# A bidirectional Mamba block with FFN on 8 cores: delta tiles kept on chip, one store and one broadcast load per tile, weights in six early pieces

## What was changed

- Every tile's replicated delta has its own place in SBUF (`REP` by sequence and tile); no load waits for decays any more.
- `delta_rows` and `c_rows` are laid out in HBM so that one 512 KB broadcast load with 4 KB rows replaces four loads of 128 KB with 1 KB rows.
- Each delta tile is stored for itself, right after its softplus; before, some were grouped in pairs and all waited for the product delta * u and the mark.
- The mark in delta goes. The border columns of the decay buffers are zeroed once, and ACT writes 255 columns beside them; the backward units lie one element further.
- The FFN weights are loaded in six pieces: w1 and w2 ahead of all C and delta transfers, h1 and h2 in halves behind the first delta tiles.
- On GpSimd the products delta * u are made tile by tile instead of in pairs. (The diff also has an ACT copy and a GpSimd form of `diagonals`, which the orders don't use.)

```diff
     "dve": ...
-                 "we p12 f0:diag1 a_neg f1:var f0:du0 f0:mark0 f0:diag0 f1:norm f0:du1 scan0 f0:mark1 scan1 scan2 scan3 "
+                 "we p12 f0:diag1 a_neg f1:var f0:du0 f0:diag0 f1:norm f0:du1 scan0 scan1 scan2 scan3 f1:conv0 prod3 "
...
-    "pool": steps("f0:rstd f1:rstd prod0 prod1 prod2 f0:du2 f0:mark2 prod4 prod5 prod6 prod8 prod9 prod10 prod12 prod13 "
-                 "f1:du0 f1:mark0 prod14 f1:du2 f1:mark2 prod16 prod17 prod18 prod19 b0:rstd_a prod20 prod21 prod22 prod23 "
+    "pool": steps("f0:rstd f1:rstd prod0 prod1 prod2 f0:du2 f0:du3 prod4 prod5 prod6 prod8 prod9 prod10 prod12 prod13 f1:du0 "
+                 "f1:du1 prod14 f1:du2 f1:du3 prod16 prod17 prod18 prod19 b0:rstd_a prod20 prod21 prod22 prod23 prod24 "
...
-    "sp": steps("c00 cl00 rep_direct c01 dstore01 rep1 affine dstore02 rep2 c10 rep3 cl01 dstore10 c11 rep4 ffn cl10 rep5 "
-                 "dstore12 rep6 cl11 rep7 rep8 rep9 out0 out1 out2"),
+    "sp": steps("ffn0 ffn1 c00 cl00 c01 rep_direct cl01 dstore01 rep01 affine ffn2 dstore02 rep02 ffn3 dstore03 rep03 ffn4 "
+                 "ffn5 c10 c11 cl10 cl11 dstore10 rep10 dstore11 rep11 dstore12 rep12 dstore13 rep13 out0 out1 out2"),
...
-    c_dram = nc.dram_tensor("c_rows", (SEQS, 2, NS, L), f32).ap()
-    delta_dram = nc.dram_tensor("delta_rows", (SEQS, NQ, 128, L), f32).ap()
+    c_dram = nc.dram_tensor("c_rows", (SEQS, 2, NJ, NK, L), f32).ap()
+    delta_dram = nc.dram_tensor("delta_rows", (SEQS, NQ, DW, NR, L), f32).ap()
...
-        REP = sb("delta_rep", [128, NREP, NR, L])
+        REP = sb("delta_rep", [128, SEQS, NQ, NR, L])
-        DA = sb("decays", [128, NDA, NK * L])
+        DA = sb("decays", [128, NDA, NK * L + 1])
...
             def c_load(s, d):
                 sp.wait_ge(c_out[s][d], 16)
-                for j in range(NJ):
-                    rows = c_dram[s, d].rearrange("(m j) l -> j m l", j=NJ)[j:j + 1]
-                    sp.dma_start(CR[DW * j:DW * (j + 1), s, d, :, :],
-                                 rows.to_broadcast([DW, NK, L])).then_inc(c_in[s][d], 16)
+                rows = c_dram[s, d].rearrange("(a j) m l -> j a (m l)", a=1).to_broadcast([NJ, DW, NK * L])
+                sp.dma_start(CR[:, s, d, :, :].rearrange("p m l -> p (m l)"), rows).then_inc(c_in[s][d], 16)
...
+            def delta_store(s, q):
+                done(sp, "act", f"f{s}:sp{q}")
+                sp.dma_start(delta_dram[s, q].rearrange("c r l -> r c l"),
+                             DEL[:, s, q, :]).then_inc(delta_out[s][q], 16)
...
-            def rep_load(n):
-                s, q, _, _ = TILES[n]
-                group = [g for g in GROUPS[s] if q in g][0]
-                sp.wait_ge(delta_out[s][group[0]], 16)
-                if n >= NREP:
-                    sp.wait_ge(dA_ready, (n - NREP + 1) * NR)
-                for j in range(NJ):
-                    sp.dma_start(REP[DW * j:DW * (j + 1), n % NREP, :, :],
-                                 delta_dram[s, q].rearrange("(r p) l -> p r l", p=DW)) \
-                        .then_inc(rep_in[n % NREP], 16)
+            def rep_load(s, q):
+                sp.wait_ge(delta_out[s][q], 16)
+                rows = delta_dram[s, q].rearrange("(a c) r l -> a c (r l)", a=1).to_broadcast([NJ, DW, NR * L])
+                sp.dma_start(REP[:, s, q, :, :].rearrange("p r l -> p (r l)"), rows).then_inc(rep_in[s][q], 16)
...
+                elif step[:3] == "ffn":
+                    piece = int(step[3:])
+                    if piece < 2:
+                        load((w1T, w2T)[piece][:, :], w[("w1_t", "w2_t")[piece]], w_ffn)
+                    else:
+                        of, to = (("h1_t", h1T), ("h2_t", h2T))[(piece - 2) // 2]
+                        half = slice(HT // 2 * (piece % 2), HT // 2 * (piece % 2 + 1))
+                        load(to[:, half, :], w[of][:, half, :], w_ffn)
...
+            nc.gpsimd.memset(DA[:, :, ::L], 0.0).then_inc(edges_ok, 1)
...
+                act.wait_ge(edges_ok, 1)
+                if n < L and not l and u < first_short + NDA:
+                    act_fn(DA[:, u % NDA, n:NK * n:L], zeros[:, 0:2], ACT.Copy)
+                lo, hi, pitch = l + (d == 0 and not l), l + n - d, L if l else n
+                delta_ = psum("f0:rep_delta")[:, L * u + lo:L * u + hi] if u < NEAR else REP[:, s, q, r, lo:hi]
                 for k in range(NK):
-                    i_ = act_fn(decays(u)[:, n * k:n * (k + 1)], delta_,
+                    i_ = act_fn(DA[:, u % NDA, pitch * k + 1:pitch * k + 1 + hi - lo], delta_,
                                 ACT.Exp, scale=AR[:, NR * q + r, k:k + 1])
```

More of the change, by code:

```diff
@@ L30 @@
 EPS = 1e-5
-LEAST_A = 1e-18
-FAR = 1e21
 NDA = 3
@@ L37 @@
 GT = L // NG
-NREP = 2
 NW = 3
@@ L43 @@
 NTAIL = 5
-GROUPS = (((0,), (1,), (2, 3)), ((0, 1), (2, 3)))
 def steps(text):
@@ L179, in readers @@
     return {"in": [("dve", f"{s}:conv{n}")], "z": [("act", f"{s}:silu_z{n}")], "xd": [("act", f"{s}:xd{n}")],
-            "dt": [("act", f"{s}:sp{n}")], "bt": [("dve", f"{s}:diag{n}")],
+            "dt": [("act", f"{s}:sp{n}")], "bt": [("act", step) if step in ORDER["act"] else ("dve", f"{s}:diag{n}")],
             "dut": [("act", step)], "a": [("act", f"{s}:silu{n}")],
@@ L232, in build @@
         PR = sb("prod", [128, 2, NR, NK, L])
+        BT = sb("b_t", [128, 2, NG * NS // 2])
         AR = sb("a_rep", [128, 2 * DT * NR, NK])
@@ L297, in decays @@
         def decays(u):
-            return DA[:, u % NDA, 0:NK * unit(u)[5]]
+            s, q, d, r, l, n = unit(u)
+            if l:
+                return DA[:, u % NDA, 0:NK * L].rearrange("p (k l) -> p k l", l=L)[:, :, 1:1 + n]
+            return DA[:, u % NDA, d:d + NK * n]
         def dbu(u):
@@ L317, in build @@
         w_front, w_comb, w_w3, w_affine, w_ffn = (sem(n) for n in ("w_front", "w_comb", "w_w3", "w_affine", "w_ffn"))
-        const_ok, zeros_ok, picked = sem("const_ok"), sem("zeros_ok"), sem("picked")
+        const_ok, zeros_ok, picked, edges_ok = (sem(n) for n in ("const_ok", "zeros_ok", "picked", "edges_ok"))
         TAKEN = {(e, k): sem(f"{e}_{k}") for e in ("pe", "act", "dve", "pool") for k in STREAMS + ("setup",)}
@@ L326, in build @@
         sums_done, gated = sem("sums_done"), sem("gated")
-        rep_first, rep_in = [sem(f"rep_first{r}") for r in range(NEAR, NR)], [sem(f"rep_in{i}") for i in range(NREP)]
-        delta_out = [{g[0]: sem(f"delta_out{s}_{g[0]}") for g in GROUPS[s]} for s in range(SEQS)]
+        rep_first = [sem(f"rep_first{r}") for r in range(NEAR, NR)]
+        rep_in = [[sem(f"rep_in{s}_{q}") for q in range(NQ)] for s in range(SEQS)]
+        delta_out = [[sem(f"delta_out{s}_{q}") for q in range(NQ)] for s in range(SEQS)]
         c_out = [[sem(f"c_out{s}_{d}") for d in range(2)] for s in range(SEQS)]
@@ L338, in rep_ready @@
         def rep_ready(eng, u):
-            n = u // NR
+            s, q, d, r, l, n = unit(u)
             if u < NEAR:
                 done(eng, "pe", "f0:rep_delta")
-            elif n == 0:
+            elif u < NR:
                 eng.wait_ge(rep_first[u - NEAR], 16 * NJ)
-            elif u % NR == 0:
-                eng.wait_ge(rep_in[n % NREP], 16 * NJ * ((n + 1) // NREP))
+            else:
+                eng.wait_ge(rep_in[s][q], 16)
         def counts(engine, step):
@@ L359, in c_store @@
                 done(sp, "act", f"f{s}:xd{d}")
-                sp.dma_start(c_dram[s, d], XD[RANK + NS:RANK + 2 * NS, s, d, :]).then_inc(c_out[s][d], 16)
+                sp.dma_start(c_dram[s, d].rearrange("j m l -> m j l"), XD[RANK + NS:RANK + 2 * NS, s, d, :]).then_inc(c_out[s][d], 16)
             def c_load(s, d):
                 sp.wait_ge(c_out[s][d], 16)
-                for j in range(NJ):
-                    rows = c_dram[s, d].rearrange("(m j) l -> j m l", j=NJ)[j:j + 1]
-                    sp.dma_start(CR[DW * j:DW * (j + 1), s, d, :, :],
-                                 rows.to_broadcast([DW, NK, L])).then_inc(c_in[s][d], 16)
@@ L377, in rep_direct @@
+            def delta_store(s, q):
+                done(sp, "act", f"f{s}:sp{q}")
+                sp.dma_start(delta_dram[s, q].rearrange("c r l -> r c l"),
+                             DEL[:, s, q, :]).then_inc(delta_out[s][q], 16)
             def rep_direct():
-                done(sp, "dve", "f0:mark0")
+                done(sp, "act", "f0:sp0")
                 for r in range(NEAR, NR):
                     for j in range(NJ):
-                        sp.dma_start(REP[DW * j:DW * (j + 1), 0, r, :],
+                        sp.dma_start(REP[DW * j:DW * (j + 1), 0, 0, r, :],
@@ L423, in take @@
                     load(pb[:, :], w["proj_b"].to_broadcast([128, C]), w_affine)
[L424 to L428, removed]
+                elif step[:3] == "ffn":
+                    piece = int(step[3:])
+                    if piece < 2:
+                        load((w1T, w2T)[piece][:, :], w[("w1_t", "w2_t")[piece]], w_ffn)
+                    else:
```

(86 more changed lines are left out.)

## The computation

```python
def _mamba(x, in_w, conv_w, conv_b, xproj_w, dt_w, dt_b, Alog, Dp, out_w):
    xi, z = split(x @ in_w.T)
    u = silu(causal_conv4(xi, conv_w) + conv_b)
    dt, Bm, Cm = split(u @ xproj_w.T)             # 8, 16, 16 columns
    delta = softplus(dt @ dt_w.T + dt_b)
    dA  = exp(delta * -exp(Alog))                 # (L, 256, 16)
    dBu = delta * Bm * u                          # (L, 256, 16)
    h[t] = dA[t] * h[t-1] + dBu[t]                # scan over 256 tokens
    y = (h * Cm).sum(states) + u * Dp
    return (y * silu(z)) @ out_w.T
out = concat(_mamba(x) + x, flip(_mamba(flip(x)) + flip(x))) @ proj_w.T + proj_b
x = x + layernorm(layernorm(out) * ln_w + ln_b)
x = x + layernorm(ffn(layernorm(x)))   # silu(a)*b, two gelu layers 512x512, 512->128
```

## The kernel as it stood

| | |
|---|---|
| time, median of 3 (range) | 194.92 us (193.5 to 196.07) |
| profiled execution, its own time | 195.58 us |
| its span, slowest core (2) / fastest core (7) | 193.7 us / 187.6 us |
| PE / DVE / ACT / POOL busy | 148.7 / 143.0 / 114.8 / 80.0 us |
| DMA in all | 13.32 MB, mean 69 GB/s |

### One profiled run, no edit

One profiled execution on the slowest core, in us unless ns is written; L12 is line 12 of the kernel. 1 busy time (PEld: TensorE's weight loads), 2 busy tenths in 40 slices (PEclk: granted clock), 3 DMA queues, 4 the chain that ended last, 5 costly groups with the idle time before them and its releaser, 6 DMA issues.

```text
span 193.7 us, 7767 instructions; the slowest of 8 cores (187.6 to 193.7 us)
## 1 busy us (share of the span) xinstructions
PE 148.7 (77%) x3390; PEld 114.0 (59%) x3390; DVE 143.0 (74%) x228; ACT 114.8 (59%) x259; POOL 80.0 (41%) x73
## 2 busy tenths in 40 slices
PE   7768888659698744997202978184999999999991
PEld 7455665437474531685101756162758788899991
DVE  2799798958999899978204699999998985443005
ACT  2647691895996890129007976892999830493150
POOL 6000149033530999900019978419463922201002
PEclk9969999988999995799955699759999999999998
DMA  4661424403234000469983903003000000000000
GB/s 77 137 129 33 112 61 114 40 8 116 50 109 118 3 7 0 117 146 307 232 184 109 222 10 113 3 0 113 3 3 0 3 3 0 0 5 29 0 3 27
DMA packets 13091, 13.32 MB, mean 69 GB/s; under 512 B 2224, under 2 KB 12280, under 8 KB 12800
## 3 DMA queue, kind: packets, MB, share of 16 engines
q1 hardware_dynamic: 13056, 12.81, 27.1%
HBM read 11.29 MB, written 1.25 MB: 65 GB/s over the span
## 4 chain that ended last, share of the span: by engine, by line
PE 31%; DVE 22%; issue 19%; ACT 11%; SPq 7%; DMA 6%; POOL 2%; DVEq 0%; ACTq 0%; POOLq 0%
DVE prod L833 12%; PE bank L1030 9%; ACT decays L619 6%; DVE normed L675 4%; ACT L540 4%; PE dbu L893 3%; DMA z_t<-in_in_t_dram 3%; SPq L356 3%; SPq L394 3%; PE dbu L1030 3%; DMA delta_rows<-delta 3%; PE y L912 2%; DVE prod L826 2%; PE bank L1036 1%; PE bank L1000 1%
## 5 line engine op out<-in xcount | busy, mean ns | idle before, releaser
L833 DVE TENSOR_TENSOR_SCAN prod<-decays,dbu 128x1024 f32<-128x1024 f32 (+1 forms) x32 | 63.3, 2006 | 17.5 <-ACT decays L619 14.6
L517 POOL TENSOR_TENSOR prod<-prod,c_rep 128x1024 f32<-128x1024 f32 (+1 forms) x32 | 60.9, 1915 | 29.9 <-DVE prod L833 15.7
L619 ACT ACTIVATE decays<-delta_rep,a_rep 128x256 f32<-128x256 f32 (+1 forms) x152 | 56.3, 452 | 23.4 <-issue 15.9
L893 PE MATMUL dbu<-b_on_diagonals,du_t 64*32 64x128 f32 x2048 | 42.0, 289 | 25.8 <-DVE prod L833 17.2
L893 PEld LDWEIGHTS dbu<-b_on_diagonals,du_t 64*32 64x32 f32 x2048 | 30.3, 111 | 37.9 <-DVE prod L833 28.1
L453 POOL TENSOR_TENSOR rstd<-var_eps,minus_half 128x1 f32<-128x1 f32 (+1 forms) x14 | 8.6, 616 | 53.9 <-DVE var_eps L668 53.9
L540 ACT ACT_TABLE_LOAD x21 | 26.9, 1283 | 1.1 <-PEq L1092 0.7
L912 PE MATMUL y<-prod,fold 128*32 128x256 f32 (+1 forms) x320 | 18.3, 377 | 3.5 <-DVE prod L840 3.4
L912 PEld LDWEIGHTS y<-prod,fold 128*32 128x32 f32 x320 | 10.7, 123 | 10.2 <-DVE prod L840 4.8
L826 DVE TENSOR_TENSOR_SCAN prod<-decays,state_between_stretches,dbu 128x128 f32<-128x128 f32 x32 | 12.4, 456 | 0.9 <-ACT decays L619 0.9
L590 ACT ACTIVATE du_t<-bank 128x512 f32<-128x512 f32 x8 | 4.8, 594 | 13.7 <-PE bank L990 13.7
(11 more groups left out here) (108 smaller groups left out, 197.8 us busy)
## 6 DMA issues: line engine op xcount, KB each, us to landing
delta_rep<-delta_rows SPq DMA_DIRECT2D x36, 128.0 KB, 2.7
c_rep<-c_rows SPq DMA_DIRECT2D x16, 128.0 KB, 3.7
h_t<-in_h_t_dram SPq DMA_DIRECT2D x2, 1024.0 KB, 11.7
w_t<-in_w_t_dram SPq DMA_DIRECT2D x3, 256.0 KB, 5.0
delta_rows<-delta SPq DMA_DIRECT2D x3, 256.0 KB, 3.0
x_tok<-in_x_dram SPq DMA_DIRECT2D x2, 128.0 KB, 3.1
in_t<-in_in_t_dram SPq DMA_DIRECT2D x2, 128.0 KB, 3.5
z_t<-in_in_t_dram SPq DMA_DIRECT2D x1, 256.0 KB, 5.9
```

The costliest lines, as they stand in the source:

```text
L517: nc.gpsimd.tensor_tensor(state(u), state(u), CR[:, s, d, :, l:l + n], ALU.mult).then_inc(pool_prod_ready, 1)
L619: i_ = act_fn(decays(u)[:, n * k:n * (k + 1)], delta_, ACT.Exp, scale=AR[:, NR * q + r, k:k + 1])
L833: nc.vector.tensor_tensor_scan(h_, a_, b_, 0.0, ALU.mult, ALU.add).then_inc(scan_done, 1)
L893: i_ = mm(o, DUT[rows, q, g, DW * r:DW * (r + 1)], DG[rows, d, g, j:NS // 2:NJ, :], start=True, stop=True)
```

## Timing with the edit

The edit cost 13.9% of the run time.

The kernel got slower: 221.93 us (221.15 to 222.27) against 194.79 us (the median of four executions, one more than in the table above), a ratio of 1.139 with a 95% interval of 1.131 to 1.147. The profiled execution spans 219.3 us on its slowest core and 211.9 us on its fastest, 25.6 and 24.3 us more than before.

The account below looks back on a forecast made before the run. From 36 to 154 us DVE's scans set the pace, except in one hole. Gains of 10.94 + 1.76 + 1 = 13.7 us, less about 1.5 us, gave 194.9 - 12.2, about 182.7 us, range 179 to 187.5 us.

Parts of the forecast that it names:

- I count nothing: At the start, the load issued at 29.54 us lands perhaps 1 us earlier, but DVE is busy then: no gain counted.
- Decays 16 to 23 find their delta on chip: At the hole, early weights, prompt delta stores and a buffer per tile end ACT's waiting for delta; 10.94 us wholly removed.
- The hole as a queue of weight bytes: DVE's 10.94 us wait before 104.14 us comes from 2.5 MB of FFN weights queued ahead of delta loads, some 12 us.
- the whole gain at 12.2 us: Whole kernel: all terms together, after giving back about 1.5 us, take 12.2 us off 194.9 us.
- The 1.76 us: DVE's wait for decays before the scan at 88.07 us, claimed to be removed too, 1.76 us.
- My 1.5 us: About 1.5 us given back: other cores have a smaller hole, and scans behind it then meet PE and GpSimd waits.
- TensorE's clock: Clock 0.74 in the hole and 0.79 in the 34 us behind it, PE on the chain there: about 1 us gained.
- The way to no gain that I named: First 50 us: early weights and 512 KB loads delay first delta and C tiles, some 8 us lost, near 192 us or above.
- the FFN tail: The kernel's end: 40 us, claimed to be untouched by the change.

## Looking back

### Why the prediction was wrong

**What made the kernel slower.** The prediction priced the weights' place in the queue and gave the merging of four loads of 128 KB into one of 512 KB no term at all, which takes the single load to be at least as fast. The main cause of the measured outcome, 221.9 us against 194.8, is that the single broadcast load is carried by few DMA engines: its outermost dimension has 4 entries. During these loads the 16 DMA engines were 23 to 25% busy at 64 to 69 GB/s, four packets were in flight for most of the time, and a load went out only every 10.3 to 11.9 us. With each load, of delta and of C, cut in four by groups of 32 partitions, the same rows read, and everything else of the change kept, the kernel took 189.7 us, and a load went out every 5.3 to 5.8 us. With each delta load cut in two, so that the outermost dimension is 2, it took 251.5 us in its one execution, with two packets in flight and a period of 15.0 to 15.8 us: smaller transfers, but slower, which no account by size, row length or number of issues gives. Cutting the stores in four as well gave 190.8 us, no difference. The Trainium skill gives this as a rule (DMA: Bandwidth & Descriptors, Rules for kernel authors): the outermost dimension caps the engines, a leading broadcast of c copies at c. The traces agree by the share and by the packets in flight, not by engine numbers, which they don't have.

**The step that failed first: "I count nothing" at the start.** I had the load of tile 1, issued at 29.54 us before, land perhaps 1 us earlier. It was issued at 37.77 us, because the delta store ahead of it, behind a C load that had just gone out and is confined in the same way, took 9.8 us; and ACT began on its data at 49.41 us. DVE then stood still for 12.46 us. Most of this went with the loads cut in four, where that wait was 2.83 us. Not all: a convolution that had waited 3.00 us waited 6.05 us with either form of the loads, and some 6 us with the stores cut too; with the loads cut in four it began at 50.37 us in place of 44.24 us. With nothing but the weights moved it began at 43.96 us, so these 6 us come from another part of the change; which, no run shows.

**"Decays 16 to 23 find their delta on chip": wrong.** These decays are those of the second sequence. The softplus of its four tiles was done at 94.1 us, but SP waits for the store of a tile, issues its load and only then stores the next, so the stores went out at 93.06, 103.13, 114.11 and 126.06 us, each but the first beside the load of the tile before it. DVE waited 8.39 and 6.79 us for these decays where it had waited 1.76 and 10.94 us. With the loads cut in four, in the same order, it did not wait for them at all: the order is harmless when a load is quick.

**The hole as a queue of weight bytes: right mechanism, mis-sized sum.** On the kernel before, the six early pieces alone removed the hole of 10.94 us and gave 190.0 us, a ratio of 0.971 (0.960 to 0.981). I had put the whole gain at 12.2 us; this measured about 5.8 us. The 1.76 us did not go with it (1.69 us). DVE's scan waits fell by 6.0 us on the slowest cores compared (18.4 to 12.4 us), as a new wait of 4.84 us for dBu came up near 65 us: PE paused 3.46 us in place of 1.26 us as the last megabyte of weights flowed, with the DMA engines 91% busy from 62 to 66 us, and then ran at a granted clock of 0.50 (1.2 GHz). My 1.5 us for waits that would take the hole's place was too little. With the last megabyte issued some 7 us earlier the pause moved to 54 to 62 us and the time stayed (190.6 us).

**The rest of the change brought nothing that these runs can tell.** The whole change with its loads cut in four took 189.7 us, the early weights alone 190.0 us. With its other parts the wait of 1.76 us was gone too, and the start was later.

**TensorE's clock: "about 1 us" back.** In the changed kernel it went the other way: the slowest core's mean was 0.880 where it had been 0.908, with PE busy for 69% of the span and not 77%. With the early weights alone it rose to 0.924; what that gave back can't be told apart from the rest.

**The way to no gain that I named** was that early weights and 512 KB loads delay the first tiles, at 8 us. That was the right place, but I gave only 0.02 to a slower kernel and 0.04 to one within 2%, and had no reason why a 512 KB load should be slow. The first tile alone cost 12.2 us (the fifth scan starts at 51.14 us, before at 38.97), and later tiles paid again.

**What held:** the busy times of DVE's scans (63.3 and 63.6 us), GpSimd (80.0 and 81.3 us), and the FFN tail, some 40 us in both.

### What to carry to other kernels

Before merging DMAs, look at the outermost dimension of both sides of the merged one: here four transfers of 32 partitions beat one with four copies in front by 32 us, though they cost three more issues each time. A transfer confined to few engines also holds up what is issued behind it on the same engines, so a single store of 3.4 us became one of 10 us. To find such a transfer, look for a stretch in which the core waits for a DMA while the DMA share is low. And bytes moved out of one hole are not free elsewhere: price the waits that the moved transfers can cause, an engine's instruction supply perhaps among them, and not only the wait that they leave.

### What the runs showed of the hardware

- Under a load and a store with an outermost dimension of 4 the DMA share was 0.23 to 0.25 and four packets were in flight for 71 to 76% of the time. With delta loads of 2 (a store of 4 beside them) it was 0.14 to 0.16, and two packets were in flight for 78 to 81%. With four loads of 32 partitions it was 0.45 to 0.58, with 16 packets and more at times and none for 22 to 31% of the time: there the share is no count of the engines.
- Two loads with an outermost dimension of 2, issued together, did not spread over other engines: 15 us per tile, against 10 to 12 us for one load with 4.
- A pause of PE, with no wait that the profile shows, followed the weights' bytes: 1.26 us on the slowest core with the queue empty, 3.46 us when the DMA engines had been at 91%, and it moved when they were moved.
- That pause ends with the instruction queue. The profile has 16 KB packets on queue q8, kind "instruction". Between 50 and 76 us the kernel before, the one with early weights and the one with the last megabyte earlier still have 30 pauses of this kind over 1 us on their eight cores, and each ends 1.25 to 1.52 us after such a packet has landed. Two landings were at most 5.4 us apart before, and up to 8.0 us with the early weights. So the pause is most likely PE's wait for instructions; no run took the packets away, so it is not shown by experiment.
